# Expert rows scattered plainly into a buffer by token and rank, and summed at the end, in place of accumulating scatters

### What does this kernel compute?

```python
E, K, F, CAP = 32, 4, 256, 128          # N = 1024 tokens, H = 512
topk_idx, topk_w = _gate(x, gate_w, gate_bias)       # K experts of each token
flat_e = topk_idx.reshape(-1)
oh = one_hot(flat_e, E)
pos = (cumsum(oh, axis=0) * oh).sum(-1) - 1
keep = pos < CAP
slot = where(keep, pos, CAP)
buf = zeros((E, CAP, H)).at[flat_e, slot].set(repeat(x, K, axis=0), mode='drop')
h = silu(einsum('ech,ehf->ecf', buf, w1)) * einsum('ech,ehf->ecf', buf, w3)
ob = einsum('ecf,efh->ech', h, w2)
y = where(keep[:, None], ob[flat_e, minimum(slot, CAP - 1)], 0.0)
out = (y.reshape(n, K, H) * topk_w[:, :, None]).sum(1)
shared = silu(x @ shared_gate) * (x @ shared_up) @ shared_down
x = x + out + shared
```

### Which lines change?

The expert scatters no longer accumulate. `ybuf` is a new DRAM buffer with a row for each token and rank, 4096 rows of 2 KB, where the rank says how many of the token's chosen experts have a lower number. Stage B fills it with zeros (8 DMAs of 1 MB beside those for `xbuf`). VectorE gets the rank by five shifted additions over the chosen experts, and each row of `xbuf` carries a target row for each expert beside the weights (576 in place of 560 floats). Expert scatters go to `ybuf` without waiting for each other; there are four `y` buffers. The residual is no longer stored early. At the end SyncE loads the rows of rank 0, 1, 2 and 3 (2 MB each), each as soon as the experts that can hold that rank have landed: rank 0 after expert 28, and so on. VectorE adds each onto `xres`, the last in four chunks, and each chunk is stored.

The diff also merges nine semaphores of stage A into three, with the same waits; that part is left out here.

```diff
@@ -52,8 +52,9 @@
 HALF = N // 2
-DX = D + 48
-NUM = D + E
+DX = D + 2 * E
+WT, TO = D, D + E
+NOWHERE = N * K
...
@@ -927,7 +922,9 @@
                         sp.dma_start(g["xbuf"][slots, :].rearrange("(r p) d -> p r d", p=P),
-                                     zero[:, :].unsqueeze(1).to_broadcast([P, RT, DX])).then_inc(xbuf_zeroed, 16)
+                                     zero[:, :].unsqueeze(1).to_broadcast([P, RT, DX])).then_inc(rows_zeroed, 16)
+                        sp.dma_start(g["ybuf"][slots, :].rearrange("(r p) d -> p r d", p=P),
+                                     zero[:, 0:D].unsqueeze(1).to_broadcast([P, RT, D])).then_inc(rows_zeroed, 16)
                     if j == 0 and not last:
...
@@ -1341,13 +1338,20 @@
         numi = sb("numi", [P, T], I32)
+        num = sb("num", [P, T])
+        count = sb("count", [P, 2, T, E // 2 + E])
         ki, kp, ke, kd = (sb(n, [P, T, K], I32) for n in ("ki", "kp", "ke", "kd"))
...
         xeT = sb("xeT", [P, CC, P])
-        y = sb("y", [P, 2, D])
+        y = sb("y", [P, 4, D])
+        yb = g["stage"][:, :, :].rearrange("p s n -> p (s n)")[:, 0:2 * T * D].rearrange("p (b t n) -> p b t n", b=2, t=T)
         hT = sb("hT", [P, FC, P])
...
@@ -1411,11 +1416,6 @@
                 sp.dma_start(xe[:, e, :], xbuf[e * CAP:(e + 1) * CAP, :]).then_inc(xe_loaded[e], 16)
-            o = out.rearrange("(t p) d -> t p d", p=P)
-            for t in range(T):
-                sp.wait_ge(s_added, t + 1)
-                sp.dma_start(o[t], xres[:, t, :]).then_inc(out_stored, 16)
...
@@ -1438,6 +1438,26 @@
                 loads(LAST, q, False, True)
+            yr = ybuf.rearrange("(t r p) d -> r p t d", r=K, p=P)
+            for r in range(K):
+                for q in range(4):
+                    sp.wait_ge(y_stored[q], 16 * (E // 4 - (q > r)))
+                if r >= 2:
+                    sp.wait_ge(combined, r - 1)
+                if r < K - 1:
+                    sp.dma_start(yb[:, r % 2, :, :], yr[r]).then_inc(yb_loaded[r % 2], 16)
+                else:
+                    for c in range(4):
+                        h = slice(2 * c, 2 * c + 2)
+                        sp.dma_start(yb[:, r % 2, h, :], yr[r][:, h, :]).then_inc(yb_loaded[1 + c], 16)
+            o = out.rearrange("(t p) d -> p t d", p=P)
+            for c in range(4):
+                h = slice(2 * c, 2 * c + 2)
+                sp.wait_ge(combined, K + c)
+                sp.dma_start(o[:, h, :], xres[:, h, :]).then_inc(out_stored, 16)
+            sp.wait_ge(out_stored, 64)
...
@@ -1451,17 +1471,16 @@
             pool.tensor_copy(e256[:, :], e256i[:, :]).then_inc(consts, 1)
-            pool.iota(numi[:, :], [[-P, T]], base=2 * N, channel_multiplier=-1).then_inc(number_ready, 1)
-            pool.wait_ge(number_ready, 1)
-            pool.tensor_copy(x3[:, :, NUM], numi[:, :]).then_inc(number_ready, 1)
-            pool.memset(x3[:, :, NUM + 1:DX], 0.0).then_inc(number_ready, 1)
+            pool.iota(numi[:, :], [[-K * P, T]], base=NOWHERE + P, channel_multiplier=-1).then_inc(consts, 1)
+            pool.memset(count[:, :, :, 0:E // 2], 0.0).then_inc(consts, 1)
+            pool.wait_ge(consts, 7)
+            pool.tensor_copy(num[:, :], numi[:, :]).then_inc(consts, 1)
             split_low(pool, c3, "sd")
...
-            pool.wait_ge(number_ready, 3)
             pool.wait_ge(idx_ready, 1)
...
@@ -1470,15 +1489,13 @@
-            pool.wait_ge(out_stored, 16 * T)
             for e in range(E):
                 pool.wait_ge(y_ready, e + 1)
-                if e:
-                    pool.wait_ge(y_added, e * 16)
-                pool.indirect_dma_start(out, bass.IndirectOffsetOnAxis(ap=ne[:, e % 4:e % 4 + 1], axis=0),
-                                        y[:, e % 2, :], None, bounds_check=N - 1, oob_is_err=False,
-                                        compute_op=ALU.add).then_inc(y_added, 16)
-            pool.wait_ge(y_added, 16 * E)
+                pool.indirect_dma_start(ybuf, bass.IndirectOffsetOnAxis(ap=ne[:, e % 4:e % 4 + 1], axis=0),
+                                        y[:, e % 4, :], None, bounds_check=NOWHERE - 1,
+                                        oob_is_err=False).then_inc(y_stored[e % 4], 16)
+            for q in range(4):
+                pool.wait_ge(y_stored[q], 16 * (E // 4))
...
@@ -1506,12 +1523,12 @@
-            def rows_out(e, slot, added):
+            def rows_out(e, slot, stored):
                 act.wait_ge(down_done, e + 1)
-                if added is not None:
-                    act.wait_ge(y_added, added)
-                act.activation(y[:, slot % 2, :], pb[6][:, :], ACT.Copy, scale=we[:, slot:slot + 1]).then_inc(y_ready, 1)
+                if stored is not None:
+                    act.wait_ge(y_stored[slot], stored)
+                act.activation(y[:, slot, :], pb[6][:, :], ACT.Copy, scale=we[:, slot:slot + 1]).then_inc(y_ready, 1)
...
@@ -1520,7 +1537,7 @@
                 if not (first and q == 0):
-                    rows_out(e - 1, (q + 3) % 4, None if first and q < 3 else e * 16 - 32)
+                    rows_out(e - 1, (q + 3) % 4, None if first else i * 16 - 16 * (q == 0))
                 act.wait_ge(h_turned, e + 1)
...
@@ -1530,7 +1547,7 @@
                     expert(i, q, False)
-            rows_out(E - 1, 3, 16 * (E - 2))
+            rows_out(E - 1, 3, 16 * (E // 4 - 1))
...
@@ -1587,10 +1605,17 @@
+            then(dve.tensor_copy(count[:, 0, :, E // 2:], chosen[:, :, :]))
+            for n, step in enumerate((1, 2, 4, 8, 16)):
+                then(dve.tensor_tensor(count[:, 1 - n % 2, :, E // 2:], count[:, n % 2, :, E // 2:],
+                                       count[:, n % 2, :, E // 2 - step:E // 2 + E - step], ALU.add))
+            st.done(dve.scalar_tensor_tensor(out=x3[:, :, TO:DX], in0=count[:, 1, :, E // 2:], scalar=-float(P),
+                                             in1=num[:, :].unsqueeze(2).to_broadcast([P, T, E]), op0=ALU.mult,
+                                             op1=ALU.add))
             dve.wait_ge(pos_done, 1)
-            dve.wait_ge(consts, 6)
             then(dve.tensor_scalar(pos[:, :, :], PS, float(CAP), None, ALU.min))
-            st.done(dve.tensor_copy(x3[:, :, D:NUM], wt[:, :, :]))
+            st.done(dve.tensor_copy(x3[:, :, WT:TO], wt[:, :, :]))
             then(dve.tensor_tensor(pos[:, :, :], pos[:, :, :],
...
@@ -1617,32 +1642,42 @@
-            def rows(e, q, first):
+            def rows(e, q, stored):
...
                 dve.tensor_copy(xeT[:, :, :], pb[0][:, :].rearrange("p (c n) -> p c n", c=CC)).then_inc(xeT_ready, 1)
-                if not first:
-                    dve.wait_ge(y_added, e * 16 - 48)
-                dve.tensor_copy(we[:, q:q + 1], xe[:, q % 2, bass.ds(e + D, 1)])
-                dve.tensor_scalar(ne[:, q:q + 1], xe[:, q % 2, NUM:NUM + 1], -1.0, 2.0 * N, ALU.mult,
+                if stored is not None:
+                    dve.wait_ge(y_stored[q], stored)
+                dve.tensor_copy(we[:, q:q + 1], xe[:, q % 2, bass.ds(e + WT, 1)])
+                dve.tensor_scalar(ne[:, q:q + 1], xe[:, q % 2, bass.ds(e + TO, 1)], -1.0, float(NOWHERE), ALU.mult,
                                   ALU.add).then_inc(xe_used, 1)
...
-            rows(0, 0, True)
+            rows(0, 0, None)
             add(T - 1)
             for e in range(3):
-                rows(e + 1, e + 1, True)
+                rows(e + 1, e + 1, None)
                 hidden(e)
...
                     e = dve.snap(i * 4 + q)
-                    rows(e, q, False)
+                    rows(e, q, i * 16)
                     hidden(e - 1)
             hidden(E - 1)
+            for r in range(K - 1):
+                dve.wait_ge(yb_loaded[r % 2], 16 * (r // 2 + 1))
+                dve.tensor_tensor(xres[:, :, :], xres[:, :, :], yb[:, r % 2, :, :], ALU.add).then_inc(combined, 1)
+                dve.wait_ge(combined, r + 1)
+            for c in range(4):
+                h = slice(2 * c, 2 * c + 2)
+                dve.wait_ge(yb_loaded[1 + c], 16 + 16 * (c == 0))
+                dve.tensor_tensor(xres[:, h, :], xres[:, h, :], yb[:, (K - 1) % 2, h, :], ALU.add).then_inc(combined, 1)
...
@@ -1789,6 +1824,8 @@
         g["xbuf"] = nc.dram_tensor("xbuf", [E * CAP, DX], F32).ap()
+        g["ybuf"] = nc.dram_tensor("ybuf", [T * K * P, D], F32).ap()
         stage_b(nc, a, g)
```

More of the change, by code:

```diff
@@ L297, in stage_a @@
         g_ready = sem("g_ready")
[L298 to L306, removed]
+        last_proj = sem("last_proj")
+        last_act = sem("last_act")
+        last_dve = sem("last_dve")
         q_hi = sem("q_hi")
@@ L505, in _ @@
                 q_chunk(j, True)
-            act.wait_ge(kl_proj, 1)
+            act.wait_ge(last_proj, 1)
             act.wait_ge(q_lo, 2 * CC)
[L509 to L512, removed]
+            act.activation(fneg[:, 0, :], pb[4][:, :], ACT.Relu, scale=-1.0).then_inc(last_act, 1)
+            act.wait_ge(last_act, 1)
```

(42 more changed lines are left out.)

### What did one profiled run look like?

How to read it: one execution, slowest core, us unless ns; L and a number is a source line. 1 busy time by engine, 2 the same in 40 slices (tenths; PEclk the granted TensorE clock), 3 DMA queues, 4 the chain that set the end, 5 groups by cost and what they waited for, 6 DMA issues and landing times. The chain is left out here.

```text
span 1256.5 us, 19164 instructions
## 1 busy us (share of the span) xinstructions
PE 1145.6 (91%) x6908; PEld 584.7 (47%) x6908; DVE 665.3 (53%) x1234; ACT 499.7 (40%) x759; POOL 402.2 (32%) x258
## 2 busy tenths in 40 slices
PE   6899999999999997898999999899778669998996
PEld 3345555555555554454445445445434224444442
DVE  4736677767676787547437537536667022111120
ACT  6655655565555543235225315315314101221221
POOL 2002333333333363328108207404205711221222
PEclk9899999999999999999999999999989779999999
DMA  7001010111110140199507706500000116898793
GB/s 303 1 17 34 33 50 33 50 33 50 33 50 33 44 140 1 60 272 260 162 1 222 193 1 186 156 0 31 4 1 29 50 61 202 280 324 290 254 332 93
DMA packets 42439, 137.26 MB, mean 109 GB/s; under 512 B 10558, under 2 KB 10814, under 8 KB 35233
## 3 DMA queue, kind: packets, MB, share of 16 engines
q1 hardware_dynamic: 35232, 132.05, 32.1%
q0 software_dynamic: 7168, 4.70, 1.8%
HBM read 120.76 MB, written 28.84 MB: 119 GB/s over the span
## 5 line engine op out<-in xcount | busy, mean ns | idle before, releaser
L82 PE MATMUL psum<-xT_hi,split 128*128 128x512 f16 x768 | 237.8, 386 | 19.5 <-issue 9.9
L399 POOL TENSOR_TENSOR ksb<-fneg,ksb 128x512 f16<-128x512 f32 x64 | 74.2, 1159 | 284.1 <-ACT ksb L455 284.1
L82 PE MATMUL psum<-xT_lo,split 128*128 128x512 f16 x384 | 148.2, 386 | 4.6 <-issue 4.5
L82 PEld LDWEIGHTS psum<-xT_hi,split 128*128 128x128 f16 (+1 forms) x768 | 75.8, 99 | 115.2 <-issue 26.7
L1719 PE MATMUL psum<-w_sb,xeT 128*128 128x512 f32 x256 | 120.2, 614 | 0.4 <-issue 0.4
L209 POOL TENSOR_TENSOR split<-stage,split 128x1024 f16<-128x1024 f32 (+1 forms) x20 | 50.3, 2521 | 206.3 <-ACT split L215 202.7
L1478 POOL DMA_INDIRECT out_y<-y,ne x32 | 49.5, 1548 | 190.2 <-DMA out_y<-y,ne 115.3
L82 PE MATMUL psum<-Wk_hi,c_hi 128*128 128x512 f16 x256 | 99.8, 390 | 10.4 <-ACT Wk_hi L431 8.9
L1623 DVE COPY xeT<-psum 128x512 f32<-128x512 f32 x32 | 22.1, 692 | 149.8 <-PE psum L1703 149.8
L82 PE MATMUL psum<-Wk_hi,c_lo 128*128 128x512 f16 x256 | 99.4, 388 | 0.0
L82 PE MATMUL psum<-Wv_hi,c_hi 128*128 128x512 f16 x256 | 97.0, 379 | 0.0
(11 more groups left out here) (235 smaller groups left out, 2221.4 us busy)
## 6 DMA issues: line engine op xcount, KB each, us to landing
w_sb<-in_w SPq DMA_DIRECT2D x32, 1024.0 KB
craw<-in_ctx SPq DMA_DIRECT2D x32, 512.0 KB, 3.3
w_sb<-in_w SPq DMA_DIRECT2D x32, 512.0 KB
xbuf<-zero SPq DMA_DIRECT2D x8, 1120.0 KB, 7.3
xe<-xbuf SPq DMA_DIRECT2D x32, 280.0 KB, 6.5
stage<-in_qk_codes SPq DMA_DIRECT2D x16, 512.0 KB, 6.5
stage<-in_qk_scales SPq DMA_DIRECT2D x64, 128.0 KB, 7.6
stage<-in_v_codes SPq DMA_DIRECT2D x4, 1024.0 KB, 7.7
```

The costliest lines, as they stand in the source:

```text
L82: ins = pe.matmul(out, lhs(a, c), rhs(b, c), start=(k == 0), stop=(k == len(passes) - 1))
L399: pool.tensor_tensor(ksb[:, par, 1, t, :], fneg[:, t, :], ksb[:, par, 0, t, :], ALU.subtract).then_inc(k_lo, 1)
```

### How long did it take before?

| what | value |
|---|---|
| median of 3 runs | 1250.98 us (1241.45 to 1258.26) |
| the profiled execution's own time | 1258.29 us, span 1256.5 us |
| PE, DVE, ACT, POOL busy share of the span | 91%, 53%, 40%, 32% |
| chain that ended last, share of `out_y<-y,ne` DMAs | 13% |
| stretch 1053 to 1247 us: TensorE granted clock; DMA share; GB/s | 0.97; 0.81; 280 |
| in it TensorE waited for the hidden rows (L1633), in 4 waits | 7.6 us |
| stretch 1225 to 1231 us: DMA share; GB/s | 0.94; 344 |
| stretch 1231 to 1237 us: DMA share; GB/s | 0.43; 102 |
| wait of GpSimd for a landed `out_y<-y,ne`, 1053 to 1247 us | 113.3 us in 25 waits |
| issue to landing of an `out_y<-y,ne` DMA, min / median / max | 2.7 / 5.6 / 8.2 us |
| issue to landing of an `xe<-xbuf` load, median | 6.5 us |

### Did it help?

The edit cost 0.77% of the run time.

The changed kernel took 1256.62 us, the median of 37 runs (1251.36 to 1263.6); the kernel before, run beside it, took 1253.2 us (1237.17 to 1267.96). The ratio is 1.0077, with a 95% interval of 1.0058 to 1.0096. That ratio leaves disturbed runs out, nearly all of them of the kernel before, whose times spread over 31 us against 12 us after; by the medians of all runs the change costs 3.4 us. The profiled execution after took 1255.66 us.

What follows compares the result with a forecast made beforehand. The prediction took the accumulating scatter chain and TensorE, side by side and nearly equal, to bound the expert phase. 1251 - 11 (experts) + 15 (longer end) = 1255 us, 8 in 10 between 1241 and 1268.

Steps and rivals of the forecast that it cites:

- What bounds the phase: Expert phase: scatter chain 6.27 us a step beside TensorE's 5.81 us; at most 14 us to win, 11 us counted on.
- the weight stream: Expert phase: weight loads need some 320 GB/s at TensorE's pace; the table's 344 holds, with little to spare.
- The longer end: After the experts: loads of ranks 2 and 3, last chunk's addition and store add about 15 us; ranks 0 and 1 hidden.
- the routing: Before the experts: its few short VectorE steps lie beside longer work; no time was added for them.
- The zero fills: Filling the new buffer with zeros lies beside longer work; no time was added for it.
- The way to the other side: All the expert phase's excess goes, clock dips included, and the ranks' loads overlap better: minus 14, plus 9, for 1246 us.

### Why was the prediction right, and where its steps missed?

The forecast was 1255 us, 4 us over the time before; the median came out at 1256.6 us, 3.4 us over the median before (7.7 parts in a thousand by the ratio). The main cause is an exchange of about equal sums. Taking the accumulation and its order away let the matmuls of the 32 experts run at their own pace, 180.6 us from the first to the last gate and up matmul in place of 196.4 and 194.3 us in two traces; and the sum over ranks, most of which lies behind the last expert's matmuls, put 15 us behind them. With that sum left out, and the residual stored early as before, the kernel took 1241.4 us, 15.2 us less than with it and less than the kernel before (ratio 0.9933). The exchange explains why the two kernels are close; the few us that are left are not explained. That the total came so near is in part luck: in the end phase two misses of the forecast, each of about 5 us, cancelled.

- **What bounds the phase: right, and the gain mis-sized.** The forecast had the chain of scatters at 6.27 us a step against 5.81 us for TensorE, so that 14 us at most could be won and 11 would be. Measured were 15.8 us against the first trace before and 13.7 us against the second. The 11 us were short because the forecast compared the chain's steps with TensorE's best pace and took a part off for the weight stream. TensorE's own 31 steps were the thing to measure (196.4 us), since it also lost clock behind its waits: after one of 3.0 us the granted clock was 0.76 from 1156 to 1162 us, a mix of its two levels, 1.2 and 2.4 GHz, and one expert's gate and up matmuls took 4.79 us in place of 3.60 us. The weight stream took nothing: at 5.81 us an expert the DMA engines moved 330, 335 and 321 GB/s at a share of 0.89, 0.90 and 0.85 (50 us each, from 1050 us on), and the gate and up matmuls waited for nothing.
- **The order of plain scatters costs nothing that shows; that of accumulating ones sets the pace.** The forecast did not separate accumulation and order. With plain scatters put back in order, the kernel took 1256.7 us and TensorE 182.8 us for its steps: a plain scatter occupied GpSimd for 0.97 us and landed in 5.3 us (median), a step of 5.99 us. An accumulating one took 1.55 us and landed in 5.6 us, and 6.1 us in a run of the kernel before with four row buffers, where a step was 6.80 us and the phase 211 us. So nearly all of the gain came with the plain writes and their four buffers, and none that shows from giving up the order. Accumulating scatters without an order were not tried, nor plain ones in order with two buffers. That the landings take so long is the load: the last accumulating scatters, with no weights in flight, landed in 2.71 us. The Trainium skill, page "DMA: Bandwidth & Descriptors", section "Anatomy of one DMA — SWDGE (gpsimd) path", fits such a DMA by 2.0 us and bytes over 436 GB/s, which would be an estimate of 2.6 us for 256 KB; the trace agrees for the scatters at the end, and under the weight stream they take twice that.
- **The longer end: the sum was right, its path was not.** Each rank is 2 MB of rows. Forecast were 15 us, for the load of rank 3, the last, behind the last scatter, its last chunk's addition and a store, with ranks 0 and 1 hidden under the experts. Measured were 15.8 us more from the last gate and up matmul to the end than in the first trace before (35.0 against 19.2 us), 14.3 us more than in the second, 15.2 us by leaving the sum out. But from the load of rank 2 to the landing of the last store it took 20.2 us, by another path. That load was issued 6 us after the last down matmul, for want of the scatter of expert 30, and took 7.4 us to land; then VectorE added the whole rank in 4.43 us and the four chunks of rank 3 in 4.6 us, and the last store took 3.6 us. The load of rank 3 waited for the buffer of rank 1, whose addition ended 10.3 us after the last down matmul, and not for the last scatter, landed 4 us earlier. The forecast took 6.1 us for a load, 5.5 us for the addition of a rank and 2 us or more for the store, but put only one chunk's addition of 1.4 us behind the last load.
- **A term that was missing and paid this back: GpSimd's DRAIN.** The forecast had the kernel before end with its last scatter. It ended 5.7 us after that scatter had landed, 5.3 us of which were a DRAIN instruction of GpSimd. In the changed kernel the same 5.3 us (1233.4 to 1238.7 us) lie beside the sum. So the sum's longer path was offset by a tail that went away, and the 15 us came out by luck as much as by the rates.
- **A term that was missing: VectorE held GpSimd up.** The scatter of expert 30 occupied GpSimd for 4.20 us in place of 0.97 us, until 0.85 us after the 4.43 us addition of rank 0 on VectorE had ended. With that addition in eight pieces it took 1.15 us, and the end got 1.3 us shorter in the trace; the median of 1256.05 us does not tell it from 1256.6 us. The Trainium skill, page "SBUF — State Buffer", section "SBUF: two separate sides", says that the two engines share a pair of SBUF ports under an exclusive lock, which a VectorE instruction with two SBUF inputs holds against a GpSimd one that reads SBUF. The trace agrees.
- **Not quite free: the routing.** The forecast put the rank counting beside longer work. The seven VectorE steps delayed the first scatter into the token buffer by 2.9 us (10.3 us after the choice of experts in place of 7.4 us). When the routing was stretched by a further 9.2 us, the kernel took 4.2 us longer by the medians, and by the ratios to the kernel before (1.016 against 1.0077) about 10 us. How much of such steps is hidden is therefore not shown; of the 2.9 us between 0 and 3 reach the end. The zero fills cost nothing that shows: the routing's choice of experts came at 961.3 us after and 961.1 us before.
- **The way to the other side did not come.** It was minus 14 and plus 9, for 1246 us. The first part was met; the second was not, since the landing of expert 30's scatter, a load, a whole addition, four chunks and a store stand in one chain.

### What carries over to other kernels?

A chain that fills its stretch of the profile is worth only the distance to what runs beside it: measure the other engine's first-to-last span, waits and clock dips included, and compare that with its best pace. A reduction that is moved from inside a pipeline to behind it is paid at full length, and here a load, VectorE's additions and the last store took back all that the pipeline had won. Follow its buffers too: with two of them the load of the last rank waited for the addition of two ranks earlier, and not for the last producer. And read the tail behind the last instruction that does work, since a change can hide it or lay it bare. Where GpSimd issues the scatters that the end waits for, keep VectorE's long instructions with two SBUF inputs short beside them; here that shortened one scatter's instruction by 3 us and the end by 1.3 us in a trace.

### What did the runs show of the hardware that was not expected?

- GpSimd's DRAIN at the end took 5.3 us in all eight traces. Where GpSimd finished last, it stood at the end of the span: with the sum left out it was 5.3 of the 9.4 us behind the last down matmul.
- The loads of 2 KB rows at the end were no faster than the weight stream: 317 and 325 GB/s over 7 and 6 us (from 1233 us on), beside 330, 335 and 321 GB/s over 50 us each. In their best stretches both moved 389 GB/s (1235 to 1240 us, and 1060 to 1067 us).
- In every trace ScalarE stood several times for 3 to 20 us between its Silu and its Copy activations of the shared expert, within the stretch in which GpSimd issued the 32 scatters into the token buffer or up to 8 us behind it; in the first trace before it was 13.6 and 13.5 us, put down to another core or an unknown queue. From the first of these scatters to the first gate and up matmul it took 62 to 72 us, from execution to execution. With the routing stretched, the waits moved behind the later scatters too. That it is the source of the spread ahead of the experts (they started at 1030 to 1043 us) is a guess: what holds ScalarE there was not tried.
- The kernel before varies more (1237 to 1268 us) than the changed one (1251 to 1264 us). Its chain of accumulating scatters takes its length from landings under load, 194 and 196 us in two traces, and 211 us in that with four buffers; with plain scatters the phase was 180.6 to 182.9 us in five traces.
